# Fewer fillers ahead of a second attention, and a router whose logits come from unnormalised rows

### What is the reference?

```python
# x: 2 x 512 x 128, ctx: 2 x 77 x 128; N = 1024 rows in 8 chunks of 128
x = x + xattn0(layernorm(x), ctx)      # 16 heads of 8, projections, softmax over 77 keys, Wo, bo
x = x + ffn0(layernorm(x))             # router: softmax(xn @ gate_w.T + gate_b), top 2 of 8 experts,
                                       # silu((xn@gw.T+gb)*(xn@uw.T+ub)) @ dw.T + db, weighted by the router
x = x + xattn1(layernorm(x), ctx)      # one head of 128, softmax over 77 keys, no weights
x = x + ffn1(layernorm(x))             # router: argmax(xn @ wr + br) of 8, gelu(xn@w1+b1) @ w2 + b2
```

### What does the change do?

The fillers ahead of the second attention are 30, not 70. The first router takes logits of x1 itself, against gate weights less their column mean (`gatec`), and VectorE multiplies them by the rows' reciprocal root when it drains them. The normalised rows xf are made by GpSimd and serve the gather alone. The loops over half-turns end at the last scores, and what follows is written out; the router has two groups of four chunks. The last turns, heads, and logits go to other PSUM banks. In `places` the one-hots of VectorE come behind the table's other factor, chunk by chunk.

```diff
-WARM_TAIL = (2, 1)
+WARM_TAIL = 1
-WARM_BETWEEN = 70
+WARM_BETWEEN = 30
-ACT_ONEHOTS = [(0, 0), (0, 1)]
-GROUPS = [[(0, 3), (3, 6), (6, 7), (7, 8)], [(0, 4), (4, 8)]]
+ACT_ONEHOTS = [(0, 0)]
+GROUPS = [[(0, 4), (4, 8)], [(0, 4), (4, 8)]]
...
+        logit = [b3[:, 256 + E * c:256 + E * (c + 1)] for c in range(C)]
+        logit[C - 2] = b4[:, 0:E]
+        heads_in = [psO] * (C - 1) + [b2]
+        x1T_in = [mis_xT] * (C - 2) + [b5[:, 0:P]] * 2
+        probT_in = [psT] * (G - 2) + [psS[0], psT]
...
             for c in range(C):
                 root(rstd1[:, c:c + 1])
+                pool.wait_ge(rstd_ready, roots[0])
+                pool.tensor_scalar(xf[:, c, :], x1[:, c, :], mv1[:, c, 0:1], rstd1[:, c:c + 1],
+                                   ALU.subtract, ALU.mult).then_inc(xf_ready, 1)
...
+            def gate_logits(c):
+
+                if c == 0:
                     dve.wait_ge(rows_s, 32)
-                dve.tensor_tensor(lg[:, a:b, :], logit[:, a:b, :], gateb_row.unsqueeze(1).broadcast_to([P, b - a, E]),
-                                  ALU.add).then_inc(lg_ready, 1)
+                dve.wait_ge(logit_ps, c + 1)
+                dve.wait_ge(rstd_ready, 3 + c + 1)
+                dve.scalar_tensor_tensor(out=lg[:, c, :], in0=logit[c], scalar=rstd1[:, c:c + 1], in1=gateb_row,
+                                         op0=ALU.mult, op1=ALU.add).then_inc(lg_ready, 1)
...
-                if g >= 8 and g % 2 == 0 and (g - 8) // 2 < C:
-                    rows_for_gate((g - 8) // 2)
...
-                for i, at in enumerate((15, 21, 23, 25)):
-                    if g == at:
-                        picks(0, i)
-                    if g == at + 1:
-                        places(0, i)
+            picks(0, 0)
+            residual(C - 3)
+            heads(C - 2)
+            gate_logits(C - 4)
+            places(0, 0)
+            residual(C - 2)
+            heads(C - 1)
+            gate_logits(C - 3)
+            residual(C - 1)
+            gate_logits(C - 2)
+            gate_logits(C - 1)
+            picks(0, 1)
+            places(0, 1)
...
-                pe.matmul(logit[:, c, :], xfT[:, c % 2, :], gate[:, 0, :], start=True, stop=True).then_inc(logit_ps, 1)
+                pe.matmul(logit[c], xfT[:, c % 2, :], gatec[:, 0, :], start=True, stop=True).then_inc(logit_ps, 1)
...
+            turn(G - 2)
+            project(C - 3)
+            gate_logits(C - 4)
+            attend(G - 3)
+            turn(G - 1)
+            ranks(0, 0)
+            heads_turned(C - 2)
+            rows_turned_for_gate(C - 3)
+            attend(G - 2)
+            project(C - 2)
+            attend(G - 1)
+            gate_logits(C - 3)
+            rows_turned_for_gate(C - 2)
+            heads_turned(C - 1)
+            keep_warm(WARM_TAIL, b0)
+            gate_logits(C - 2)
+            project(C - 1)
+            keep_warm(WARM_TAIL, b0)
+            rows_turned_for_gate(C - 1)
+            keep_warm(WARM_TAIL, b0)
+            gate_logits(C - 1)
+            keep_warm(WARM_TAIL, b0)
+            ranks(0, 1)
```

More of the change, by code:

```diff
@@ L236, in two_blocks @@
         mis_onT, mis_out, mis_xT = psX[:, 0:128], psX[:, 128:256], psX[:, 256:384]
-        logit = b3[:, 256:256 + C * E].rearrange("p (c e) -> p c e", e=E)
+        logit = [b3[:, 256 + E * c:256 + E * (c + 1)] for c in range(C)]
[3 more added lines that the diff above has]
+        probT_in = [psT] * (G - 2) + [psS[0], psT]
         logit1 = [t[:, 384:384 + CB * E].rearrange("p (c e) -> p c e", e=E) for t in (psX, psO)]
@@ L653, in values @@
                 last.then_inc(vblk_ready, 1)
-            def gate_logits(a, b):
-                if a == 0:
+            def gate_logits(c):
+                if c == 0:
                     dve.wait_ge(rows_s, 32)
-                dve.tensor_tensor(lg[:, a:b, :], logit[:, a:b, :], gateb_row.unsqueeze(1).broadcast_to([P, b - a, E]),
-                                  ALU.add).then_inc(lg_ready, 1)
+                dve.wait_ge(logit_ps, c + 1)
+                dve.wait_ge(rstd_ready, 3 + c + 1)
+                dve.scalar_tensor_tensor(out=lg[:, c, :], in0=logit[c], scalar=rstd1[:, c:c + 1], in1=gateb_row,
+                                         op0=ALU.mult, op1=ALU.add).then_inc(lg_ready, 1)
             def scores(g):
@@ L667, in scores @@
                 link(dve.tensor_reduce(smax[:, g % 2, :], s, AX.X, ALU.max))
-                if g >= 11 and g % 2:
-                    gate_logits((g - 11) // 2, (g - 11) // 2 + 1)
+                if g >= 9 and g % 2:
+                    gate_logits((g - 9) // 2)
                 if g == 0:
@@ L678, in heads @@
             def heads(c):
-                o = psO[:, 0:H * OW].rearrange("p (h w) -> p h w", h=H)
+                o = heads_in[c][:, 0:H * OW].rearrange("p (h w) -> p h w", h=H)
                 dve.wait_ge(o_ps, 2 * c + 2)
@@ L696, in residual @@
                 stats(x1[:, :, :], stat1, mv1, rstd1, range(c, c + 1))
-            def rows_for_gate(c):
-                dve.wait_ge(rstd_ready, 3 + c + 1)
-                normal(xf[:, c, :], x1[:, :, :], mv1, rstd1, c).then_inc(xf_ready, 1)
             def picks(l, i):
@@ L704, in picks @@
                 n, choices = b - a, (2, 1)[l]
-                if l == 0 and i == 0:
+                if l == 0:
                     dve.wait_ge(lg_ready, b)
                     dve.wait_ge(const2_s, 16)
[L708 to L711, removed]
                 else:
@@ L749, in places @@
                 else:
[L750 to L757, removed]
+                    dve.tensor_copy(lanef[:, a:b, js], lane[:, a:b, js])
                 link(dve.tensor_tensor(tilef[:, a:b, js], slot[:, a:b, js], lane[:, a:b, js], ALU.subtract))
@@ L767, in places @@
                 last.then_inc(spread_ready[l], 1)
+                if (l, i) not in ACT_ONEHOTS:
+                    if l == 1 and i == 0:
+                        dve.wait_ge(table2_ps[0], 1)
+                    for c in range(a, b):
+                        for j in range(choices):
+                            last = dve.tensor_scalar(onehot[:, c, j, :], counts[:, 2 * P:3 * P], lanef[:, c, j:j + 1],
+                                                     None, ALU.is_equal)
+                        last.then_inc(onehot_ready[l], 1)
             def rows_of(l, table, a, b):
@@ L859, in choice_weights @@
                 link(last)
-            for g in range(G + 11):
-                if g < G:
-                    scores(g)
+            for g in range(G):
+                scores(g)
                 if g < B:
@@ L876, in _ @@
                     queries(2, psX)
-                if g >= 8 and g % 2 == 0 and (g - 8) // 2 < C:
-                    rows_for_gate((g - 8) // 2)
-                if g >= 4 and g % 2 == 0 and (g - 4) // 2 < C:
+                if g >= 4 and g % 2 == 0:
                     heads((g - 4) // 2)
-                if g >= 6 and g % 2 == 0 and (g - 6) // 2 < C:
+                if g >= 6 and g % 2 == 0:
                     residual((g - 6) // 2)
-                for i, at in enumerate((15, 21, 23, 25)):
-                    if g == at:
-                        picks(0, i)
-                    if g == at + 1:
-                        places(0, i)
+            picks(0, 0)
[11 more added lines that the diff above has]
+            places(0, 1)
             weights_apart()
@@ L1047, in gate_rows @@
                     act.wait_ge(logit_ps, c - 1)
-                act.copy(xfT[:, c % 2, :], mis_xT).then_inc(xfT_ready, 1)
+                act.copy(xfT[:, c % 2, :], x1T_in[c]).then_inc(xfT_ready, 1)
             onehot_steps = [0]
@@ L1092, in _, with probabilities_turned, heads_turned @@
                 values_context(b)
-            for g in range(G + 8):
+            def probabilities_turned(g):
+                act.wait_ge(pT_ps, g + 1)
+                if g >= 2:
+                    act.wait_ge(o_ps, g - 1)
+                act.copy(probT[:, g % 2, :], probT_in[g][:, 0:WP]).then_inc(pT_ready, 1)
+            def heads_turned(c):
+                act.wait_ge(onT_ps, c + 1)
+                if 1 <= c < C - 1:
+                    act.wait_ge(xfT_ps, c)
+                if c >= 1:
+                    act.wait_ge(out_ps, c)
+                act.activation(onT[:, c % 2, :], mis_onT, ACT.Identity, bias=vec("bv")).then_inc(onT_ready, 1)
@@ L1095, in _ @@
+            for g in range(G):
                 if g == 5:
                     query_rows(2, psX)
[L1097 to L1119, removed]
+                if g >= 7 and g % 2 == 1:
+                    heads_turned((g - 5) // 2)
+                    gate_rows((g - 7) // 2)
+                if g >= 2:
+                    probabilities_turned(g - 2)
+                act.wait_ge(sub_ready, g + 1)
+                act.activation(prob[:, g % 3, 0:W], prob[:, g % 3, 0:W], ACT.Exp).then_inc(exp_ready, 1)
@@ L1120, in _ @@
+                if g == 5:
+                    heads_turned(0)
+            probabilities_turned(G - 2)
```

(77 more changed lines are left out.)

### What did one profiled run look like?

One profiled execution on the slowest core, in us unless ns is written; L12 is line 12 of the kernel. 1 busy time (PEld: TensorE's weight loads), 2 busy tenths in 40 slices (PEclk: granted clock), 3 DMA queues, 4 the chain that ended last, 5 costly groups with the idle time before them and its releaser, 6 DMA issues.

```text
span 225.5 us, 4570 instructions
## 1 busy us (share of the span) xinstructions
PE 191.5 (85%) x1451; PEld 153.5 (68%) x1451; DVE 135.6 (60%) x554; ACT 108.5 (48%) x277; POOL 89.1 (39%) x109
## 2 busy tenths in 40 slices
PE   8498989999996379999999998999799189995940
PEld 2367768888893245999999998544377137994940
DVE  3768957778966884666655666260669874331220
ACT  2404455555456631788888888200447204662420
POOL 2760100000001027577777763301015047777750
PEclk9979999999999659999999999999999769999795
DMA  5999990000000001199739990060000513498200
GB/s 150 289 435 429 431 411 18 12 15 12 13 15 25 15 0 58 41 293 399 262 91 321 339 238 29 13 185 0 3 0 1 186 28 115 120 231 301 56 20 5
DMA packets 13279, 31.59 MB, mean 140 GB/s; under 512 B 2487, under 2 KB 6997, under 8 KB 12613
## 3 DMA queue, kind: packets, MB, share of 16 engines
q1 hardware_dynamic: 10773, 26.21, 32.0%
q0 software_dynamic: 2480, 5.05, 9.0%
HBM read 28.11 MB, written 3.67 MB: 141 GB/s over the span
## 4 chain that ended last, share of the span: by engine, by line
PE 65%; DVE 17%; issue 6%; DMA 5%; POOL 3%; ACT 1%; POOLq 1%; SPq 0%; DVEq 0%
PE psT L1235 12%; PE psO L1518 10%; PE psS L1486 9%; PE psO L1371 6%; PE psS L1349 5%; PE psT L1486 4%; DMA out<-vblk,dest 3%; PE psT L1360 3%; PE psS L1501 2%; PE psT L1277 2%; DVE stat L560 2%; PE psX L1469 1%; DMA x<-in_x 1%; POOL out L509 1%; PE psS L1350 1%
## 5 line engine op out<-in xcount | busy, mean ns | idle before, releaser
L502 POOL DMA_INDIRECT xs<-rows,token x38 | 36.9, 971 | 30.6 <-DVE token L771 18.5
L462 POOL TENSOR_TENSOR rstd<-rstd,neghalf 128x1 f32<-128x1 f32 (+1 forms) x14 | 10.5, 750 | 78.5 <-DVE rstd L567 78.5
L1235 PE MATMUL psT<-idle_ones 128*128 128x512 bf16 x128 | 33.3, 423 | 1.0 <-POOL idle_ones L450 1.0
L1235 PEld LDWEIGHTS psT<-idle_ones 128*128 128x128 bf16 x128 | 13.5, 107 | 18.3 <-issue 6.4
L509 POOL DMA_INDIRECT back<-vblk,dest x20 | 20.1, 1007 | 11.0 <-issue 5.5
L1371 PEld LDWEIGHTS psO<-vblk,probT 128*128 128x128 f32 x160 | 19.2, 192 | 0.1
L1104 ACT ACTIVATE prob<-prob 128x616 f32<-128x616 f32 x16 | 11.5, 717 | 16.1 <-DVE prob L674 16.1
L1371 PE MATMUL psO<-vblk,probT 128*128 128x18 f32 (+1 forms) x160 | 19.0, 259 | 0.0
L1518 PE MATMUL psO<-over_w,xbo 128*128 128x128 f32 x128 | 18.0, 286 | 1.0 <-DVE vblk L931 1.0
L1156 ACT ACTIVATE xbo<-psS,w 128x128 f32<-128x128 f32 x32 | 9.1, 368 | 17.5 <-PE psS L1501 17.5
L1518 PEld LDWEIGHTS psO<-over_w,xbo 128*128 128x128 f32 x128 | 16.4, 201 | 1.4 <-DVE vblk L931 1.4
(11 more groups left out here) (231 smaller groups left out, 415.2 us busy)
## 6 DMA issues: line engine op xcount, KB each, us to landing
over_w<-in_wgu SPq DMA_DIRECT2D x12, 412.0 KB, 4.8
over_w<-in_dw SPq DMA_DIRECT2D x12, 324.0 KB, 5.9
wgu<-in_wgu SPq DMA_DIRECT2D x2, 1648.0 KB, 10.7
dw<-in_dw SPq DMA_DIRECT2D x1, 2592.0 KB, 18.1
w<-in_w SPq DMA_DIRECT2D x1, 2576.0 KB, 27.6
w<-in_w SPq DMA_DIRECT2D x1, 2048.0 KB, 23.2
over_w<-in_w SPq DMA_DIRECT2D x4, 322.0 KB, 6.1
kblk<-back SPq DMA_DIRECT2D x8, 128.0 KB, 2.3
```

The lines of the kernel that those rows point to most:

```text
L502: pool.indirect_dma_start(xs[t % RING][:, 0:width], None, source, bass.IndirectOffsetOnAxis(ap=token[l][:, t:t + 1], axis=0)).then_inc(gat ...
L1235: pe.matmul(bank[:, :].rearrange("p (k t) -> p k t", k=4), idle_ones[:, :], idle_ones[:, :].unsqueeze(1).broadcast_to([P, 4, P]), start=Tr ...
```

### How fast was the old version?

| | |
|---|---|
| median of 3 runs | 226.08 us (224.01 to 226.29) |
| profiled execution | 227.32 us, span 225.5 us |
| mean granted TensorE clock | 0.932 |
| TensorE (PE) busy | 191.5 us, 85% of the span |
| VectorE (DVE) busy | 135.6 us, 60% |
| ScalarE (ACT) busy | 108.5 us, 48% |
| GpSimd (POOL) busy | 89.1 us, 39% |
| fillers (L1235) into psT, x128 | 33.3 us |

### What was expected?

The prediction shortened two stretches of the chain that ends last, before the second attention and at the first router: 226.1 - 6.8 - 4.5 = 214.8 us, with freed VectorE 214.5 us, 80% range 211.0 to 218.0.

### What happened to the run time?

New time over old: 0.953, so faster.

The changed kernel takes 214.01 us (median of 4 runs, 213.83 to 216.79), the kernel before 225.19 us in the same comparison (224.01 to 226.29): ratio 0.953, 95% interval 0.943 to 0.963. The profiled execution after has a span of 211.9 us, at a mean granted clock of 0.942. An execution more than 1.5% above the fastest of its kernel counts as slow: the profiled one of the kernel before (227.32 us) is one, and the medians and ranges under Experiments leave such executions out.

The account below looks back on a forecast made before the run.

Parts of the forecast that it names:

- 6.8 had been forecast: Ahead of the second attention: thirty fillers end near 148.6, the first rows' turn starts near 150.4, taking 6.8 us off the path.
- 4.5 had been forecast: End of the first attention, first router: 3.8 us from an earlier table plus perhaps 0.7 of overlap, 4.5 us gained.
- VectorE's last drain of logits: End of the first attention: the drain needs just the root, so it comes at 72.5 in place of 78.09 us.
- From the last drain to the table: First router: 5.2 us, the old 3.39 plus about 1.8 for three more chunks of picks and one-hots; table at 77.7.
- The overlap of the last half-turns with the heads: End of the first attention: the last half-turns overlap the heads, for perhaps another 0.7 us gained.
- A little more from the freed VectorE: VectorE, freed of work, gives a little more, bringing the sum from 214.8 to 214.5 us.
- TensorE's clock: Behind the first attention: granted clock already 0.50 and expected to stay so, the eighteen fillers behind the table costing the same.
- The base: The time of the kernel before from which the gains were subtracted: 226.1 us.
- The way to a slower end: Second attention: clock falls to 0.50, doubling some 9 us of work; four-chunk group gives back 4.5; 228.3 us, slower chance 0.02.

### Why was the prediction right, and which of its steps missed?

The main cause of the gain is that forty fillers fewer stand ahead of the second attention: some 7 of the 11.2 us. Seventy of them kept TensorE for 15.11 us from 142.08, while the first four chunks' rows were complete at 150.33; the turn of those rows (TensorE's transposes) waited for TensorE alone. With thirty the end of that turn stands 9.66 us behind the start of the last tile's down products, in place of 16.70: 7.04 us, where 6.8 had been forecast. Two runs show it from both sides: the changed kernel with seventy fillers again took 221.33 us against 214.01, and the kernel before with nothing but thirty fillers took 217.33 against 223.98.

The rest, 217.33 - 214.01 = 3.3 us, came with the change of the first router, for which 4.5 had been forecast. In that forecast VectorE's last drain of logits out of PSUM needs only the root of the last residual's rows. That was right in the main: the drain follows the residual by 1.82 us (1.65 forecast) in place of 7.20, though what ends last ahead of it is the logits product (70.48) and not the root (70.37). Neither half of that, unnormalised rows and larger groups, is enough by itself. With the last chunk's logits taken from normalised rows again the changed kernel took 215.94 us, the drain then following by 4.15 us. The kernel before with two groups in place of four, its rows still normalised ahead of the logits and six one-hots moved from ScalarE to VectorE, took 225.24 us against 225.13. There the drain came 4.0 us sooner after the residual, but the larger group gave back 3.4 of it on its way to the table. The written-out end of the loop, the other PSUM banks and the new order in `places` were not run by themselves.

Four smaller steps missed.

- From the last drain to the table 5.2 us had been estimated; it measured 5.70. The overlap of the last half-turns with the heads, for which 0.7 us had been allowed, gave 1.26 us. Together the way from the last scores to the table became 4.33 us shorter (1.26 + 5.38 - 2.31), near the 4.5.
- "A little more from the freed VectorE" (0.3 us) was wrong. From the first to the last scores of the first attention it takes 44.95 us in place of 44.43. Taking the normalising off VectorE did not shorten that stretch, where TensorE is the busiest engine: in the trace before it was busy for all of the 15 us from 45 to 60.
- TensorE's clock was expected to stay as before behind the first attention, so that the eighteen fillers behind the table would cost the same. It fell sooner: it was 0.50 from 68 to 70 us, a stretch granted 1.00 before, where it fell only in the stretch from 74 to 76. The eighteen fillers took 6.58 us in place of 6.07, and the way from the table to the first product of the experts became 0.51 us longer. The lengthened loop and this are most of what lies between 4.5 forecast and 3.3 measured: 4.33 - 0.52 - 0.51 = 3.30. Two more differences, 0.45 us more in the experts and 0.42 less at the second table, nearly cancel; no run tells what made them.
- The base: 226.1 us was used for the kernel before, which measured 225.19 with one more run. The forecast gain of 11.6 us was 11.2 by the medians, and 10.3 by the two spans without the stretches in which only the clock of the profiled executions differed.

That 214.5 us came so near to 214.01 is in part luck: a router's share put too high by 1.2 us, the 0.3 us from VectorE that did not come and a base too high by 0.9 pull in opposite directions.

The way to a slower end that the prediction named needed nearly 2 us of idle TensorE behind the thirty fillers. It was 0.27 us, because the turn begins as soon as the first two chunks are combined (144.52) and the fillers end at 144.25; the granted clock was 1.00 throughout the second attention. That the danger is real, if far smaller than the 9 us set on it, shows in the changed kernel with no filler at all: TensorE idled for 6.77 us, the clock was 0.50 from 140 to 148 us, and the kernel took 215.94 us, 1.9 more; about half of the 2.5 us that its trace shows lost lies in a second dip of the clock, which had no long idle stretch ahead of it. "The default state is throttled, and activity releases the throttle", as the Trainium skill has it (TensorE: Matmul & The Clock Gate, What's actually happening); the idle stretch agrees, with 0.50 at its end and 1.00 where thirty fillers stand in it; the second dip, at 152 to 156 us while TensorE was busy, does not follow from it.

### What carries over to other kernels?

Size a filler by the end of the wait that it covers, read in the trace: what of the fillers runs on behind the data they wait beside is paid in full (here the forty more ran for 8.5 us, of which 1.4 still lay in the wait, and 7.0 were paid), and with none the next stage begins at half clock (here 1.9 us in all). Where a per-row scale commutes with a product, drain with the scale, so that the scale's computation runs beside the product and not ahead of it. Merging groups of a serial chain brings the first step of the last group nearer, but look at what the larger group then takes: in the kernel before, with two groups in place of four, that was 3.4 of the 4.0 us gained, with six one-hots moved to VectorE as well.

### What did the runs show of the hardware?

- GpSimd needs 0.80 us for a 128x128 f32 subtract-and-multiply by two per-row scalars (L520), for which VectorE took 0.34 us in the kernel before. GpSimd being about two times slower at streaming elementwise work is what the Trainium skill says (Trainium Architecture — The Big Picture, The five engines, in one table); here it is 2.3 times. It costs nothing where the changed kernel has it: the last one ends at 71.27 us, and the gather, released by the table, begins at 77.49. Put back into the path for one chunk it was a third of the 2.33 us lost.
- The clock can fall with no long idle stretch. In the kernel before with thirty fillers it was 0.50 from 156 to 158 us, in a stage where the changed kernel, with the same products and fillers, was granted 1.00 throughout; TensorE's longest gap in the 6 us ahead was 0.96 us. The profiled execution before had dips at 12 and 210 us that the one after had not, though the gaps ahead were alike: 1.39 us in both at the first, 2.78 and 2.58 at the second. From the rows' turn to the second router's picks the dip in the kernel with thirty fillers made 17.65 us (147.97 to 165.62) of 16.29. A difference of 1 to 2 us between single profiles of these kernels can be that alone.
